# Router gates as three bf16 parts, and the first stage's gate rows made inside the loop

## The chip, the cores and the metric

The program runs on one core of a Trainium2 chip. TensorE (PE) does the matmuls and its weight loads run beside them (PEld), VectorE (DVE) and ScalarE (ACT) work on SBUF and PSUM, GpSimd (POOL) on SBUF alone, SyncE (SP) issues transfers. The metric is the device time of one execution in microseconds, as the median of several runs. Before the change it was 2449.61 us (three runs, 2448.64 to 2454.67).

## The reference

A two-layer token model on 128 images with 128 text tokens each, 146 tokens per sequence and 64 channels. Cut to what the change touches:

```python
# stage 1: 6 experts, top 2
rh = relu(features @ router_w1 + router_b1)
expert_logits = softmax(rh @ router_w2 + router_b2)
top_w, top_i = top_k(expert_logits, 2)
routing_weights = softmax(top_w)
h1 = relu(einsum('bsd,edh->bseh', features, expert_w1) + expert_b1)
h2 = relu(einsum('bseh,ehf->bsef', h1, expert_w2) + expert_b2)
expert_out = einsum('bsef,efo->bseo', h2, expert_w3) + expert_b3
combined = sum(expert_out[top_i] * routing_weights)
# stage 2: 8 experts, top 2
weights = sum(tp[..., None] * one_hot(ti, 8))
for e in range(8):
    hh = silu(flat @ w1[e].T) * (flat @ w3[e].T)
    out = out + weights[:, e:e + 1] * (hh @ w2[e].T)
```

Around them stand a tokenizer, a linear attention, a time mixing and a softmax attention, and a normalisation pass ahead of each. The change touches the two expert stages, the choice of experts ahead of each, and the loading and preparing of constants at the start.

## The kernel before, in words

Activations are held with channels on partitions: two sequences' 64 channels fill the 128 partitions ("half" 0 and 1), and the 9344 columns are cut into 19 tiles of 492 (the last 488). Each engine has its program written out in order; semaphores tie them together. The program is a chain of blocks, and in each block every engine runs its own loop.

**Choosing the experts** (`choose_experts`, L920 to L1027) is a chain of VectorE operations, each waiting for the one before. At its end L1026 casts the gates to fp32r (a rounded fp32 that TensorE takes) and L1027 (recorded as L988) makes what the rounding left; both stand side by side in `gates`.

**First expert stage** (`experts0`, L1030). GpSimd copies a tile's gates into `gf` (L1146), TensorE turns them by four transposes (`gate_rows`, L1059), ScalarE copies the rows to `gt` as fp32r (`gate_out`, L1118). All 19 tiles are turned before the main loop begins. The main loop has 57 steps, three per tile (c = 0, 1, 2), each for two experts. In a step TensorE runs, in this order:

- `first` of the next step (L1066): 64 rows by 128 columns, the two halves at once;
- `second` of this step (L1076): 64 by 64, four at once;
- `third` of the step before (L1096): 64 by 64, four at once; at c = 0 the expert bias goes ahead of it (L1091), which waits until VectorE has added the previous tile (`added`);
- `spread` of this step (L1083): two matmuls of 128 rows by 128 columns, one per expert, one after the other, which copy an expert's gate row to all partitions with the 0/1 matrix `pick0`.

VectorE's order sets much of what TensorE waits for. Per step it runs `odd_out` (L1154) and `gated` (L1162, the product of hidden values and spread gates, for which the next `third` waits). At c = 0 `add` of the previous tile (four operations, L1171) stands between them. `add` waits for the last `third` of its tile.

**Second expert stage** (`experts1`, L1184). 209 steps, 11 per tile: two pairs of up-projections (L1222, L1227), `spread` (L1237, 64 rows by 128 columns, both halves at once, fp32r), down-projection (L1247). Here the gate rows are already turned inside the loop, once per tile (L1256).

**Start.** ScalarE issues some 60 small loads (L324), then the text (L326). VectorE prepares tables (L375 to L396).

Of the kernel before, what the change touches and what calls it, by code (L numbers as in the profile page):

```python
# [31 lines left out]
D = 64  # L32
# [22 lines left out]
def constants():  # L55
# [39 lines left out]
    c0 = np.arange(E0 * 128)[None, :]  # L95
    parts["pick0"] = ((r // D == c0 % 128 // D) & (r % D < 2 * E0) & (r % D % E0 == c0 // 128)).astype(np.float32)
    c1 = np.arange(CH1 * 128)[None, :]
    parts["pick1"] = ((r % D < 2 * E1) & (r % E1 == c1 // HID)).astype(np.float32)
# [46 lines left out]
def build(nc, ap, out, stop=99):  # L145
# [42 lines left out]
    with stack:  # L188
# [22 lines left out]
        b_e3 = sbuf(stack, "b_e3", [128, D])  # L211
        pick0 = sbuf(stack, "pick0", [128, E0, 128], F32R)
# [17 lines left out]
        with ExitStack() as ctx:  # L230
# [12 lines left out]
            raw_rt = sbuf(ctx, "raw_rt", [128, E1])  # L243
            spare = sbuf(ctx, "spare", [128, SPANS["pick1"][0] - keep_w])
# [17 lines left out]
            def load_small():  # L262
# [4 lines left out]
                for h in range(2):  # L267
# [8 lines left out]
                    for n in range(2):  # L276
                        small.append((b_e3[D * h + E0 * n:D * h + E0 * n + E0, :], ap["eb3"]))
# [20 lines left out]
            with nc.Block() as block:  # L298
# [10 lines left out]
                def _(pool):  # L309
# [4 lines left out]
                    nc.gpsimd.memset(b_e3[:, :], 0.0)  # L314
# [50 lines left out]
                def _(dve):  # L365
# [12 lines left out]
                    step(nc.vector.tensor_tensor(decay[:, T:T + REM], raw_decay[:, T:T + REM], table("causal")[:, T2:T2 + REM], ALU.mult))  # L378
                    n = step(nc.vector.tensor_scalar(unmix[:, :], mix[:, :], -1.0, 1.0, ALU.mult, ALU.add))
                    dve.wait_ge(prep, n)  # L380

# [538 lines left out]
        def choose_experts(tag, logits, E, gates, weights=None):  # L920
# [8 lines left out]
            with ExitStack() as ctx:  # L929
# [16 lines left out]
                with nc.Block() as block:  # L946
# [31 lines left out]
                    def _(dve):  # L978
# [46 lines left out]
                        tt(one[:, :, :], one[:, :, :], two[:, :, :], ALU.add)  # L1025
                        chain(nc.vector.tensor_copy(gates[:, :, 0:E], one[:, :, :]))  # L1026
                        tt(gates[:, :, E:2 * E], one[:, :, :], gates[:, :, 0:E].bitcast(F32), ALU.subtract)  # L1027


        def experts0(xn, gates):  # L1030
            CH = E0 // 2
            LAG = 1
            s = signals(gate_fixed=1, gate_rows=1, gate_out=1, h1=CH, h1_out=CH, h2=CH, h2_even=CH, h2_odd=CH,
                        spread=CH, gated=CH, summed=CH, even_added=1, added=1)

            with ExitStack() as ctx:
# [4 lines left out]
                gt = sbuf(ctx, "m_gt", [128, COLS], F32R)  # L1041
                gf_zeroed = plain("m_gf_zeroed")
                H1B, H2B, SPB, OUTB = 0, 2, 4, 6
                ROWB = (4, 5, 6, 7)
# [5 lines left out]
                with nc.Block() as block:  # L1050

                    @block.tensor
                    def _(pe):
                        def gate_rows(t):
                            pe.wait_ge(s["gate_fixed"].sem, s["gate_fixed"].at(t))
                            pe.wait_ge(s["gate_out"].sem, s["gate_out"].at(t - 4))
                            g = wide(t) // 4
                            for n in range(4):
                                mm = nc.tensor.transpose(bank[ROWB[t % 4]][:, n * g:n * g + g],  # L1059
                                                         gf[0:g, t % 2, n, :, :].rearrange("p b e -> p (b e)"), table("eye")[0:g, 0:g])  # L1060
# [871 lines left out]
```

## Time and profile before

| what | value |
|---|---|
| median of 3 runs | 2449.61 us |
| profiled execution, its own time | 2443.07 us |
| its span, first to last instruction | 2441.3 us |
| granted TensorE clock, mean of the span | 0.953 |
| PE busy | 2156.9 us, 88% |
| DVE busy | 1744.1 us, 71% |
| ACT busy | 1243.5 us, 51% |
| POOL busy | 218.7 us, 9% |

The profiled execution lies 6.5 us under the median of the runs. A PE row in the trace starts when the group's weight load starts; a matmul's end is modelled, so intervals from start to start are safer than durations. `x4` in a PE row counts matmul instructions: an fp32 matmul is two of them.

### The profile page before, as it was taken

To read this page: it belongs to the slowest core of one execution; us is meant where nothing else is said; L and a number is where in the kernel's file an instruction comes from. 1 tells how busy PE (TensorE), PEld (TensorE's weight loads), DVE (VectorE), ACT (ScalarE), POOL (GpSimd) and SP (SyncE) were. 2 spreads that over 40 slices of the span, in tenths; PEclk is the share of its full clock that TensorE was granted. 3 is DMA by queue.
4 is the path that set the end of the run, shared out by engine and by line. 5 is a ranking of instruction groups with operands and counts; after the bars stand their busy time and mean duration, and the time that the engine had idled before them with its cause. 6 is when DMAs were issued, how large, how long until landed. Compare 5 with 4: busy or idle time off the path is not lost. (4 is left out here: it accounts for less than half of the span.)

```text
span 2441.3 us, 51859 instructions
## 1 busy us (share of the span) xinstructions
PE 2156.9 (88%) x21282; PEld 1119.2 (46%) x21282; DVE 1744.1 (71%) x2146; ACT 1243.5 (51%) x2341; POOL 218.7 (9%) x246
## 2 busy tenths in 40 slices
PE   4799999999987699988877999996679999999999
PEld 2356666666653322236634666664423333333333
DVE  0377777777755466649987888885577777777777
ACT  1655555555555444464365888887423333333332
POOL 0011111111110000001141111110000000000000
PEclk8799999999998799999997999998589999999999
DMA  8000000000000000000000000000100000000000
GB/s 269 1 2 2 2 2 2 2 2 2 2 2 1 1 1 1 1 0 3 3 1 1 2 2 2 2 2 1 41 1 9 9 9 5 9 9 9 9 5 13
DMA packets 10250, 26.92 MB, mean 11 GB/s; under 512 B 4896, under 2 KB 7968, under 8 KB 8992
## 3 DMA queue, kind: packets, MB, share of 16 engines
q1 hardware_dynamic: 5328, 16.46, 1.9%
q10 hardware_dynamic: 4688, 7.15, 1.2%
q8 instruction: 171, 2.80, 0.5%
q14 instruction: 63, 0.52, 0.1%
HBM read 18.81 MB, written 4.78 MB: 10 GB/s over the span
## 5 line engine op out<-in xcount | busy, mean ns | idle before, releaser
L1284 ACT ACTIVATE e_silu<-banks 128x984 f32<-128x984 f32 (+3 forms) x209 | 206.9, 990 | 429.1 <-PE banks L1222 427.6
L1311 DVE TENSOR_TENSOR e_prod<-banks,e_silu 128x984 f32<-128x984 f32 (+3 forms) x209 | 247.0, 1182 | 141.0 <-ACT e_silu L1284 132.4
L855 DVE TENSOR_TENSOR a_sc<-banks,const 128x1168 f32<-128x1168 f32 x128 | 175.5, 1371 | 150.0 <-PE banks L702 150.0
L1315 DVE TENSOR_TENSOR e_hg<-banks,e_prod 128x984 f32<-128x984 f32 (+3 forms) x209 | 247.0, 1182 | 7.3
L1222 PE MATMUL banks<-normed,e_w 64*128 64x492 f32 (+2 forms) x836 | 228.8, 624 | 0.0
L1247 PE MATMUL banks<-e_hg,e_w 128*64 128x492 f32 (+2 forms) x836 | 218.3, 601 | 0.7 <-DVE e_hg L1315 0.7
L1227 PE MATMUL banks<-normed,e_w 64*128 64x492 f32 (+2 forms) x836 | 207.6, 573 | 0.3 <-DVE e_prod L1311 0.3
L1684 ACT ACTIVATE s_pr<-s_pr,s_mx 128x128 f32<-128x128 f32 x512 | 156.6, 392 | 18.0 <-DVE s_mx L1745 18.0
L715 PE MATMUL banks<-a_sc,a_xt 128*64 128x292 f32 x1024 | 154.1, 421 | 0.8 <-ACT a_gs L796 0.8
L779 ACT ACTIVATE a_relu<-banks 128x584 f32<-128x584 f32 x128 | 84.1, 657 | 108.1 <-PE banks L671 105.1
L840 POOL TENSOR_TENSOR a_qn<-a_q,a_di 128x584 f32<-128x584 f32 x64 | 91.3, 1427 | 496.3 <-ACT a_di L790 496.3
L796 ACT COPY a_gs<-banks 128x584 f32<-128x584 f32 x128 | 83.8, 655 | 95.1 <-PE banks L720 95.1
L1222 PEld LDWEIGHTS banks<-normed,e_w 64*128 64x128 f32 (+1 forms) x836 | 61.7, 181 | 149.8 <-issue 149.4
L1123 ACT ACTIVATE m_h<-banks,b_e 128x984 f32<-128x984 f32 (+1 forms) x57 | 61.6, 1080 | 130.2 <-PE banks L1066 130.2
L452 PE MATMUL banks<-n_sq,const 128*128 128x492 f32 (+1 forms) x190 | 111.2, 671 | 17.2 <-POOL n_sq L546 11.9
L1227 PEld LDWEIGHTS banks<-normed,e_w 64*128 64x128 f32 (+1 forms) x836 | 79.6, 184 | 94.5 <-issue 51.3
L1237 PE MATMUL banks<-e_gt,e_pick 64*128 64x492 f32 (+1 forms) x418 | 121.0, 573 | 0.2
L686 PE MATMUL banks<-a_qk,const 128*128 128x292 f32 x256 | 80.3, 437 | 30.6 <-ACT a_xt L783 30.1
L698 PE MATMUL banks<-a_qn,a_k 32*128 32x146 f32 x2048 | 100.7, 311 | 6.5 <-POOL a_qn L840 5.0
L589 DVE TENSOR_TENSOR normed<-banks,n_rstd 128x492 f32<-128x492 f32 (+1 forms) x57 | 38.2, 670 | 94.2 <-ACT n_rstd L520 94.2
L671 PE MATMUL banks<-normed,w_kq 64*128 64x292 f32 x512 | 100.5, 470 | 2.5 <-ACT a_xt L783 1.7
L457 PE MATMUL banks<-resid,const 128*128 128x492 f32 (+1 forms) x152 | 80.9, 621 | 24.6 <-PEq L179 20.6
(234 smaller groups left out, 4046.0 us busy)
## 6 DMA issues: line engine op xcount, KB each, us to landing
image<-in_x SPq DMA_DIRECT2D x4, 2048.0 KB, 16.4
out_h<-resid SPq DMA_DIRECT2D x18, 246.0 KB, 2.1
resid<-in_txt ACTq DMA_DIRECT2D x1, 4096.0 KB, 20.0
e_w<-in_w SPq DMA_DIRECT2D x4, 340.0 KB, 5.3
w_tok<-in_wtok SPq DMA_DIRECT2D x2, 400.0 KB, 5.1
spare<-in_const ACTq DMA_DIRECT2D x1, 713.0 KB
c_raw_pick<-in_const SPq DMA_DIRECT2D x1, 704.0 KB, 7.6
const<-in_const ACTq DMA_DIRECT2D x1, 701.0 KB
```

The costliest lines, as they stand in the source:

```text
L452: nc.tensor.matmul(bank[SUM[u]][:, 0:wide(t)], table("mean"), sq[:, u, 0:wide(t)], start=True, stop=True).then_inc(s["summed"].sem, 1)
L698: nc.tensor.matmul(bank[SCB + r][:, b * T:b * T + T], k[head(r), u, c, b, p * T:p * T + 128], qn[head(r), u, c, b, p * T:p * T + T], start ...
L715: nc.tensor.matmul(bank[GB_ + b][half(hh), 0:W], xt[:, u, 0, p, half(b)], sc[:, ring, hh:4:2, b * T:b * T + T], start=True, stop=False, sk ...
L855: nc.vector.tensor_tensor(sc[:, ring, :, :], psum[:, SCB:SCB + 4, 0:W], table("causal")[:, 0:W].unsqueeze(1).broadcast_to([128, 4, W]), AL ...
L1222: mm = nc.tensor.matmul(bank[AB + b][0:n, 0:w], w1[half(b), 128 * c:128 * c + n], xn[half(b), span(t)], start=True, stop=True)
L1227: mm = nc.tensor.matmul(bank[BB + b][0:n, 0:w], w3[half(b), 128 * c:128 * c + n], xn[half(b), span(t)], start=True, stop=True)
L1237: mm = nc.tensor.matmul(bank[SPB + b][:, 0:w], pick1[half(b), c, :], gt[half(b), t % 2, 0:w], start=True, stop=True)
L1247: mm = nc.tensor.matmul(bank[OUTB[t % 2]][half(b), 0:w], w2[0:n, c, :], hg[0:n, q, b, 0:w], start=(c == 0), stop=(c == CH1 - 1))
L1284: nc.scalar.activation(silu[0:n, :, 0:w], psum[0:n, AB:AB + 2, 0:w], ACT.Silu).then_inc(s["silu"].sem, 1)
L1311: nc.vector.tensor_tensor(prod[0:n, :, 0:w], psum[0:n, BB:BB + 2, 0:w], silu[0:n, :, 0:w], ALU.mult).then_inc(s["product"].sem, 1)
L1315: nc.vector.tensor_tensor(hg[0:n, at % RING, :, 0:w], psum[0:n, SPB:SPB + 2, 0:w], prod[0:n, :, 0:w], ALU.mult).then_inc(s["gated"].sem, 1)
L1684: last = nc.scalar.activation(pr[:, p, h, b, :], pr[:, p, h, b, :], ACT.Exp, bias=mx[:, p, h, b:b + 1])
```

## The change

1. `choose_experts` writes the gates as plain fp32; the cast and the subtraction at its end are gone.
2. In both expert stages GpSimd now makes three bf16 parts per tile (a part, what it leaves, the part of that, and the last rest): six operations with three waits between them, where one copy was.
3. `gt`, `pick0`, `pick1` and the expert bias are bf16. The bias is held as three bf16 parts, made by five small VectorE operations at the start and loaded by three small transfers per half instead of two. `pick0` has half as many columns.
4. In the first stage the gates of an expert pair lie in separate halves of the partitions, so `spread` takes 64 rows for each of the two experts, in different halves of the array.
5. In the first stage the rows are no longer turned for all tiles ahead of the loop. Tile 0 is turned ahead of it; tile t + 1 is turned in tile t at c = 1, between `second` and the bias. The turned rows go to the bank that `spread` uses, so the transposes wait for `gated` of (t, 0), and `spread` of (t, 1) waits for ScalarE's copy.
6. The bias takes three bf16 matmuls per half.

On PE, the head of the first expert stage and its first tile, before (m_gf holds the gates to be turned, m_gt the turned rows, L1076 is `second`, L1096 `third`):

```order
L1059 MATMUL banks<-const,m_gf 128x123 x72
L1059 MATMUL banks<-const,m_gf 128x122 x4
L1066 MATMUL banks<-normed,w_e 128x492 x4
L1076 MATMUL banks<-m_h,w_e 64x492 x4
L1083 MATMUL banks<-m_gt,pick 128x492 x2
L1066 MATMUL banks<-normed,w_e 128x492 x2
L1076 MATMUL banks<-m_h,w_e 64x492 x4
L1091 MATMUL banks<-m_gt,b_e 64x492 x2
L1096 MATMUL banks<-m_hg,w_e 64x492 x4
L1083 MATMUL banks<-m_gt,pick 128x492 x2
```

The same place on PE now (L1067 are the transposes, L1102 the bias, L1107 `third`, L1093 `spread`):

```order
L1067 MATMUL banks<-const,m_gf 128x123 x4
L1074 MATMUL banks<-normed,w_e 128x492 x4
L1084 MATMUL banks<-m_h,w_e 64x492 x4
L1093 MATMUL banks<-m_gt,pick 128x492 x2
L1074 MATMUL banks<-normed,w_e 128x492 x2
L1084 MATMUL banks<-m_h,w_e 64x492 x4
L1067 MATMUL banks<-const,m_gf 128x123 x4
L1102 MATMUL banks<-m_gt,b_e 64x492 x6
L1107 MATMUL banks<-m_hg,w_e 64x492 x4
L1093 MATMUL banks<-m_gt,pick 128x492 x2
```

Seventy-two of the 76 transposes left the head; four stand in each tile but the last, ahead of the bias. On PE with its waits, that place in a tile now:

```order
L1067 MATMUL banks<-const,m_gf 128x123 [waits gated,gate_fixed]
L1067 MATMUL banks<-const,m_gf 128x123 x3
L1102 MATMUL banks<-m_gt,b_e 64x492 [waits added]
L1102 MATMUL banks<-m_gt,b_e 64x492 x5
L1107 MATMUL banks<-m_hg,w_e 64x492 [waits gated]
L1107 MATMUL banks<-m_hg,w_e 64x492 x3
L1093 MATMUL banks<-m_gt,pick 128x492 [waits gate_out,gated]
```

The bias, which waited for `added` alone, now stands behind a wait for `gated`.

```diff
-                        tt(one[:, :, :], one[:, :, :], two[:, :, :], ALU.add)
-                        chain(nc.vector.tensor_copy(gates[:, :, 0:E], one[:, :, :]))
-                        tt(gates[:, :, E:2 * E], one[:, :, :], gates[:, :, 0:E].bitcast(F32), ALU.subtract)
+                        tt(gates[:, :, :], one[:, :, :], two[:, :, :], ALU.add)
...
                         def gate_rows(t):
                             pe.wait_ge(s["gate_fixed"].sem, s["gate_fixed"].at(t))
-                            pe.wait_ge(s["gate_out"].sem, s["gate_out"].at(t - 4))
+                            pe.wait_ge(s["gated"].sem, s["gated"].at(t - 1, 0))
...
                         def spread(t, c):
                             pe.wait_ge(s["gated"].sem, s["gated"].at(t, c - 1))
+                            rows_out = t + 1 if c > 0 and t + 1 < NT else t
+                            pe.wait_ge(s["gate_out"].sem, s["gate_out"].at(rows_out))
                             for e in range(2):
-                                mm = nc.tensor.matmul(bank[SPB + e][:, 0:wide(t)], pick0[:, 2 * c + e, :], gt[:, span(t)],
+                                mm = nc.tensor.matmul(bank[SPB + e][:, 0:wide(t)], pick0[half(e), c, :], gt[half(e), t % 2, 0:wide(t)],
...
-                                for b in range(2):
-                                    nc.tensor.matmul(bank[OUTB + b][0:D, 0:wide(t)], b_e3[half(b), :],
-                                                     gt[half(b), span(t)].bitcast(F32), start=True, stop=False)
+                                for n in range(3):
+                                    for b in range(2):
+                                        nc.tensor.matmul(bank[OUTB + b][0:D, 0:wide(t)], b_e3[half(b), n, :],
+                                                         gt[half(b), t % 2, 0:wide(t)], start=(n == 0), stop=False)
...
-                        for t in range(NT):
-                            gate_rows(t)
-                        pe.wait_ge(s["gate_out"].sem, s["gate_out"].at(NT - 1))
+                        gate_rows(0)
                         first(0, 0)
                         for at in range(ALL + LAG):
...
+                            if at < ALL - CH and at % CH == 1:
+                                gate_rows(at // CH + 1)
...
-                            nc.gpsimd.tensor_copy(gf[:, t % 2, :, :, 0:2 * E0],
...
+                            nc.gpsimd.tensor_copy(part[:, 0, :, :, :], g).then_inc(s["gate_part"].sem, 1)
+                            pool.wait_ge(s["gate_part"].sem, s["gate_part"].at(t, 0))
+                            nc.gpsimd.tensor_copy(third_of(0), twice(part[:, 0, :, :, :]))
+                            nc.gpsimd.tensor_tensor(left[:, :, :, :], g, part[:, 0, :, :, :], ALU.subtract).then_inc(s["gate_part"].sem, 1)
+                            pool.wait_ge(s["gate_part"].sem, s["gate_part"].at(t, 1))
+                            nc.gpsimd.tensor_copy(part[:, 1, :, :, :], left[:, :, :, :]).then_inc(s["gate_part"].sem, 1)
+                            pool.wait_ge(s["gate_part"].sem, s["gate_part"].at(t, 2))
+                            nc.gpsimd.tensor_copy(third_of(1), twice(part[:, 1, :, :, :]))
+                            nc.gpsimd.tensor_tensor(third_of(2), twice(left[:, :, :, :]), twice(part[:, 1, :, :, :]),
+                                                    ALU.subtract).then_inc(s["gate_part"].sem, 1)
...
-                gt = sbuf(ctx, "e_gt", [128, 2, WIDE], F32R)
+                gt = sbuf(ctx, "e_gt", [128, 2, WIDE], BF16)
```

## Rows read from the trace of the kernel before

**Rows 1.** Busy time by stretch: us, busy us (instructions) by engine, PEclk, DMA share, GB/s
```profile
822.26:1058.96 236.70, 224.10 (x1330) 65.24 (x1330) 157.98 (x190) 95.66 (x114) 0.00 (x0) 0.99 0.00 1
...
824.80:828.20 3.40, 3.40 (x13) 0.42 (x11) 0.00 (x0) 1.08 (x1) 0.00 (x0) 0.50 0.00 0
```

**Rows 2.** Timeline, VectorE, one tile of the first stage: start us, us, group [idle before]
```profile
936.16 2.73 DVE L1171 TENSOR_TENSOR resid<-banks,resid 64x492 f32<-64x492 f32 x4
938.93 1.18 DVE L1162 TENSOR_TENSOR m_hg<-banks,m_h 128x984 f32<-128x984 f32 x1
942.07 1.18 DVE L1162 TENSOR_TENSOR m_hg<-banks,m_h 128x984 f32<-128x984 f32 x1 [1.32 <-PE banks L1083]
948.24 0.66 DVE L1171 TENSOR_TENSOR resid<-banks,resid 64x492 f32<-64x492 f32 x1
```

**Rows 3.** Timeline, TensorE, the same tile
```profile
938.96 1.04 PE L1091 MATMUL banks<-m_gt,b_e 64*64 64x492 f32 x4 [0.21 <-DVE resid L1171]
940.17 1.05 PE L1096 MATMUL banks<-m_hg,w_e 64*64 64x492 f32 x8 [0.17 <-DVE m_hg L1162]
941.15 0.71 PE L1083 MATMUL banks<-m_gt,pick 128*128 128x492 f32 x2
941.79 1.10 PE L1066 MATMUL banks<-normed,w_e 64*128 64x492 f32 x4
942.82 1.06 PE L1076 MATMUL banks<-m_h,w_e 64*64 64x492 f32 x8
```

**Rows 4.** Timeline, TensorE, one step of the second stage
```profile
2102.55 0.99 PE L1227 MATMUL banks<-normed,e_w 64*128 64x492 f32 x4
2103.20 0.57 PE L1237 MATMUL banks<-e_gt,e_pick 64*128 64x492 f32 x2
2103.70 1.05 PE L1247 MATMUL banks<-e_hg,e_w 128*64 128x492 f32 x4
2104.67 1.09 PE L1222 MATMUL banks<-normed,e_w 64*128 64x492 f32 x4
2105.60 0.58 PE L1227 MATMUL banks<-normed,e_w 64*128 64x492 f32 x2
```

**Rows 5.** Instructions of line L1118: count, ns min/median/max, first and last start, forms
```profile
L1118 ACT CAST m_gt<-banks x19: 565/568/571, 811.2 to 821.6; 128x492 fp32r<-128x492 f32 x18, 128x488 fp32r<-128x488 f32 x1
```

**Rows 6.** Timeline, TensorE, transposes inside the second stage's loop
```profile
2079.74 0.64 PE L1256 MATMUL banks<-const,e_gf 123*128 123x123 f32 x4
2080.31 1.10 PE L1222 MATMUL banks<-normed,e_w 64*128 64x492 f32 x4
```

**Rows 7.** Timeline, heads of the first and the second stage
```profile
810.06 11.55 PE L1059 MATMUL banks<-const,m_gf 123*128 123x123 f32 x76 [31.11 <-POOL m_gf L1146]
822.26 1.10 PE L1066 MATMUL banks<-normed,w_e 64*128 64x492 f32 x4 [0.65 <-ACT m_gt L1118]
1787.29 0.70 PEld L1256 LDWEIGHTS banks<-const,e_gf 123*128 123x128 f32 x4 [36.98 <-POOL e_gf L1294]
1788.30 0.51 PEld L1222 LDWEIGHTS banks<-normed,e_w 64*128 64x128 f32 x4 [0.31 <-issue]
```

**Rows 8.** Groups of GpSimd instructions: line, operation, count | busy us, mean ns
```profile
L831 POOL TENSOR_TENSOR a_xr<-normed,const 128x128 f32<-128x128 f32 x32 | 13.8, 432 | 0.1
L1146 POOL COPY m_gf<-gates 123x96 f32<-123x96 f32 x19 | 5.0, 267 | 6.2 <-PE banks L1059 6.2
```

**Rows 9.** Timeline, ends of the two choices of experts
```profile
804.73 0.64 DVE L1026 CAST gates<-c_one 123x912 fp32r<-123x912 f32 x1
805.40 1.11 DVE L988 TENSOR_TENSOR gates<-c_one,gates 123x912 fp32r<-123x912 f32 x1
1782.17 0.79 DVE L1026 CAST gates<-c_one 123x1216 fp32r<-123x1216 f32 x1
1783.00 1.43 DVE L988 TENSOR_TENSOR gates<-c_one,gates 123x1216 fp32r<-123x1216 f32 x1
```

**Rows 10.** Timeline, start of the program, ScalarE's transfers
```profile
30.18 0.85 ACTq L324 DMA_DIRECT2D b_e<-in_eb  x2
```

More of the change, by code:

```diff
@@ L94, in constants @@
     r = np.arange(128)[:, None]
[L95 to L96 removed]
+    c0 = np.arange(E0 // 2 * 128)[None, :]
+    parts["pick0"] = ((r % D < 6 * E0) & (r % D // (3 * E0) == c0 % 128 // D)
+                      & (r % D % E0 == c0 // 128 * 2 + r // D)).astype(np.float32)
     c1 = np.arange(CH1 * 128)[None, :]
[L98 removed]
+    parts["pick1"] = ((r % D < 3 * E1) & (r % E1 == c1 // HID)).astype(np.float32)
     at, spans = 0, {}
@@ L275, in load_small @@
                     small.append((w_e3[rows, :, :], ap["ew3"]))
-                    for n in range(2):
-                        small.append((b_e3[D * h + E0 * n:D * h + E0 * n + E0, :], ap["eb3"]))
+                    for n in range(3):
+                        at = D * h + (3 * h + n) * E0
+                        small.append((raw_b3[at:at + E0, 0, :], ap["eb3"]))
                     for n in range(2):
@@ L1040, in experts0 @@
                 gf = sbuf(ctx, "m_gf", [GROUP, 2, 4, 2, D])
-                gt = sbuf(ctx, "m_gt", [128, COLS], F32R)
+                part = sbuf(ctx, "m_part", [GROUP, 2, 4, 2, E0], BF16)
+                left = sbuf(ctx, "m_left", [GROUP, 4, 2, E0])
+                gt = sbuf(ctx, "m_gt", [128, 2, WIDE], BF16)
                 gf_zeroed = plain("m_gf_zeroed")
                 H1B, H2B, SPB, OUTB = 0, 2, 4, 6
-                ROWB = (4, 5, 6, 7)
                 ALL = NT * CH
@@ L1117, in gate_out @@
                             act.wait_ge(s["gate_rows"].sem, s["gate_rows"].at(t))
-                            nc.scalar.copy(gt[:, span(t)], bank[ROWB[t % 4]][:, 0:wide(t)]).then_inc(s["gate_out"].sem, 1)
+                            act.wait_ge(s["spread"].sem, s["spread"].at(t - 2, CH - 1))
+                            nc.scalar.copy(gt[:, t % 2, 0:wide(t)], bank[SPB][:, 0:wide(t)]).then_inc(s["gate_out"].sem, 1)
                         def first_out(t, c, q):
@@ L1130, in even_out @@
                                                  bias=b_e2[:, 2 * c:2 * c + 1]).then_inc(s["h2_even"].sem, 1)
-                        for t in range(NT):
-                            gate_out(t)
+                        gate_out(0)
                         first_out(0, 0, 0)
@@ L1138, in _ @@
                             even_out(*divmod(at, CH), at % 2)
+                            if at < ALL - CH and at % CH == 1:
+                                gate_out(at // CH + 1)
                     @block.gpsimd
@@ L1145, in _, with third_of, twice @@
                             pool.wait_ge(s["gate_rows"].sem, s["gate_rows"].at(t - 2))
-                            nc.gpsimd.tensor_copy(gf[:, t % 2, :, :, 0:2 * E0],
-                                                  gates[:, 8 * t:8 * t + 8, :].bitcast(F32).rearrange("p (b j) e -> p j b e", b=2)
-                                                  ).then_inc(s["gate_fixed"].sem, 1)
+                            g = gates[:, 8 * t:8 * t + 8, :].rearrange("p (b j) e -> p j b e", b=2)
+                            def third_of(n):
+                                rows = gf[:, t % 2, :, :, 0:6 * E0].rearrange("p j h (b k) -> p j h b k", b=2)
+                                return rows[:, :, :, :, n * E0:n * E0 + E0]
+                            def twice(values):
+                                return values.unsqueeze(2).broadcast_to([GROUP, 4, 2, 2, E0])
+                            nc.gpsimd.tensor_copy(part[:, 0, :, :, :], g).then_inc(s["gate_part"].sem, 1)
[8 more added lines that the diff above has]
+                                                    ALU.subtract).then_inc(s["gate_part"].sem, 1)
+                            pool.wait_ge(s["gate_part"].sem, s["gate_part"].at(t, 3))
+                            pool.sem_inc(s["gate_fixed"].sem, 1)
                     @block.vector
@@ L1194, in experts1 @@
                 gf = sbuf(ctx, "e_gf", [GROUP, 4, 2, D])
-                gt = sbuf(ctx, "e_gt", [128, 2, WIDE], F32R)
+                part = sbuf(ctx, "e_part", [GROUP, 2, 4, 2, E1], BF16)
+                left = sbuf(ctx, "e_left", [GROUP, 4, 2, E1])
+                gt = sbuf(ctx, "e_gt", [128, 2, WIDE], BF16)
                 gf_zeroed = plain("e_gf_zeroed")
@@ L1293, in _ @@
                             pool.wait_ge(s["gate_rows"].sem, s["gate_rows"].at(t - 1))
-                            nc.gpsimd.tensor_copy(gf[:, :, :, 0:2 * E1],
-                                                  gates[:, 8 * t:8 * t + 8, :].bitcast(F32).rearrange("p (b j) e -> p j b e", b=2)
-                                                  ).then_inc(s["gate_fixed"].sem, 1)
+                            g = gates[:, 8 * t:8 * t + 8, :].rearrange("p (b j) e -> p j b e", b=2)
+                            nc.gpsimd.tensor_copy(part[:, 0, :, :, :], g).then_inc(s["gate_part"].sem, 1)
+                            pool.wait_ge(s["gate_part"].sem, s["gate_part"].at(t, 0))
+                            nc.gpsimd.tensor_copy(gf[:, :, :, 0:E1], part[:, 0, :, :, :])
+                            nc.gpsimd.tensor_tensor(left[:, :, :, :], g, part[:, 0, :, :, :], ALU.subtract).then_inc(s["gate_part"].sem, 1)
+                            pool.wait_ge(s["gate_part"].sem, s["gate_part"].at(t, 1))
+                            nc.gpsimd.tensor_copy(part[:, 1, :, :, :], left[:, :, :, :]).then_inc(s["gate_part"].sem, 1)
+                            pool.wait_ge(s["gate_part"].sem, s["gate_part"].at(t, 2))
+                            nc.gpsimd.tensor_copy(gf[:, :, :, E1:2 * E1], part[:, 1, :, :, :])
+                            nc.gpsimd.tensor_tensor(gf[:, :, :, 2 * E1:3 * E1], left[:, :, :, :], part[:, 1, :, :, :],
+                                                    ALU.subtract).then_inc(s["gate_part"].sem, 1)
+                            pool.wait_ge(s["gate_part"].sem, s["gate_part"].at(t, 3))
+                            pool.sem_inc(s["gate_fixed"].sem, 1)
                     @block.vector
```

28 lines of the change are left out of this document (18 added, 10 removed).

## The prediction

> **What bounds the kernel now.** I read the busy time by stretch first, then the timeline of one tile of the first expert stage, engine by engine, then one step of the second stage, then what lies ahead of both loops. The reader is to see four things.
>
> The first stage's loop takes 236.7 us for 19 tiles with TensorE busy 224.1 of it [rows 1], yet TensorE doesn't set its pace alone. VectorE starts `add` at 936.16, runs 2.73 us, then `gated` from 938.93 for 1.18 us, until 940.11 [rows 2]. TensorE's `third` starts at 940.17, at its end [rows 3]. From there TensorE runs without a pause through two more `third`, and when the last one is done the next `add` starts, at 948.24 [rows 2]. So a tile is a circle of 12.08 us: 3.95 us on VectorE, 8.07 us on TensorE, 0.06 us between. In the VectorE part TensorE has only the bias to do, at 938.96 [rows 3], and then it waits: the bias costs nothing now.
>
> Second, the lengths. 492 columns at the granted full clock, 2.4 GHz, are 0.205 us a pass. An fp32 group of four passes is 0.82 us; L1222 to L1227 is 0.93 [rows 4], so an exposed weight load of 128 columns adds some 0.11 (of 64 columns half of that, an estimate). From L1227 at 2102.55 to L1247 at 2103.70 are 1.15 us [rows 4]: 0.82 for L1227, and 0.33 for the fp32r `spread` and the change to another shape. That leaves one pass for `spread` and about 0.1 for the change. fp32r already runs in one pass. In the first stage `third` to `spread` is 0.98 (load 0.05, four passes, change 0.1) and `spread` to `first` 0.64, for a load, two passes one after the other and a change [rows 3].
>
> Third, the first stage turns 76 tiles of gates from 810.06 until its first `first` at 822.26 [rows 7]: 12.20 us in which no main work runs.
>
> Fourth, both choices of experts end with a cast and a subtraction on VectorE that nothing covers [rows 9].
>
> **The change, part by part.**
>
> Head of the first stage. It keeps one set of four transposes. The second stage has just that: 1787.29 to 1788.30 at the low clock, 1.01 us [rows 7]. So −12.20 + 1.01 = −11.2. GpSimd must first make three parts of tile 0: four copies and two subtractions where one copy was. A copy of 96 elements takes 0.27, a subtraction of 128 elements 0.43 [rows 8]; for 48 to 96 elements I take 0.35. That is 4 x 0.27 + 2 x 0.35 = 1.8, with four hand-overs of 0.05 less some overlap of neighbours 1.9, less the copy that was: +1.6. No row shows a bf16 cast or runs of six elements on GpSimd; the bounds are +1.0 (all overlap) and +3.5 (twice the time). Sum −9.6. In later tiles these 2 us lie beside 12 us of main work.
>
> The circle in the first stage. The transposes come after `gated`, and the bias stands behind them. In the second stage four transposes with load and change take 2079.74 to 2080.31, 0.57 us [rows 6]. The bias, three bf16 passes, is 0.62; its load takes the place of the one that `third` had. So `third` starts 1.19 us later than now. That is the step which turns the gain: bias and transposes, hidden or out of the loop before, both enter the circle. Against that, `spread` takes one pass instead of two and has the shape of `first`, so that `first` streams on with its load hidden, as L1222 into L1227 does for its second half. From `spread` to `second` it is now 0.64 + 1.03 = 1.67 [rows 3]; then 0.11 + 0.205 + 0.82 + 0.1 = 1.23. Two of the three lie on the circle: −0.88. The circle grows by 0.31 us, in tiles 1 to 17: +5.3. Tile 18 has no transposes, and its bias hides again: between −0.4 and −0.88, take −0.6. Tile 0 has no `add` ahead of it: one set of transposes, three shorter `spread`, a shorter bias, part of it waiting for ScalarE; take −0.7. Loop: +4.0.
>
> What is late next. ScalarE's copy of the rows takes 0.57 [rows 5], while bias and `third` take 1.44: spare about 0.75 us. `gated` starts 0.91 us after `spread` starts [rows 2, 3], of which one pass goes; it ends some 0.2 us before `second` does. Both hold. No row shows a bf16 matmul: bounded by the fp32r pass (0.205) and the four passes of fp32 (0.82), I take fp32r, the nearest row.
>
> "TensorEngine Tiling (Array Packing)" of the Trainium skill, section Key Properties, says that a change of tiling mode drains TensorE. The 0.1 us at each change [rows 4] agrees. By the rule the transposes pay for two changes where the bias alone pays for none that counts; without the drain the transposes would be 0.1 to 0.15 us cheaper and the loop some 2 us shorter.
>
> Choice of experts. 804.73 to 806.51 and 1782.17 to 1784.43 [rows 9], with the gaps ahead −1.8 and −2.3.
>
> Second stage. The loop has the same passes, and `spread` has its load under L1227. I take 0 for 209 steps; the 0.02 us that 1.15 − 0.82 − 0.205 − 0.1 leaves unexplained bounds it at −4, a drain that bf16 might bring is a rival below. Its head pays the GpSimd parts: +1.6 (+1.0 to +3.5).
>
> Start. Two more small transfers on ScalarE's queue at 0.43 each [rows 10] are +0.9; the table behind them is shorter by 384 columns of 128 rows, which gives some back: +0.5 (0 to +0.9). The five small VectorE operations end long before the text has landed.
>
> Sum: −9.6 + 4.0 − 1.8 − 2.3 + 1.6 + 0.5 = −7.6. The profiled execution would go from 2443.07 to 2435.5. It lies 6.5 us under the median of the runs; off the median of 2449.61 the same difference gives **2442.0 us**.
>
> **The rivals.**
>
> *Quick bf16 loads.* The load ahead of `spread` shrinks from 0.11 towards nothing: up to 0.11 x 2 x 18 = 4 us; with most of that and a little in the second stage −3.5, time 2438.5. For it: in the first stage that load stays exposed, as every `spread` follows a group of another shape [rows 3]. Against it: no bf16 load in this trace. "TensorE: Matmul & The Clock Gate" of the Trainium skill, section Weight-path perf modes, has a fast weight load for 128 weights that are not fp32, read as four chunks at once; by that the load would nearly vanish, and the time would be that 2438.5.
>
> *The head gives back less.* The clock was low again from 824.80 to 828.20 while the loop started [rows 1]. If the loop starts cold, without 76 transposes ahead of it, and stays so for another 3.4 us, that is up to +1.7; GpSimd's parts at the dear end are +1.9 twice. Time about 2447, no change that can be told.
>
> *bf16 and fp32 side by side drain the array* (slower). If TensorE empties when it goes from bf16 to fp32, as it does between shapes, each bf16 group pays about 0.1 plus a load of 0.11: in the first stage at bias to `third` and at two `spread`, 0.6 x 17 = +10, in the second stage at L1227 to `spread`, 209 x 0.2 = +42. Time about 2494; it decides from 0.04 us per step of the second stage on. Against it: fp32 to fp32r, also a change of passes, shows no gap [rows 4].
>
> **How the numbers follow.** A measurement of this kernel tells from no change what is over about 0.3%, 7.3 us. Forecast 45%, quick loads 20%, head gives back less 27%, drain 8%. The forecast lies at that bound, so half of its chance counts as faster and half as within; quick loads are faster nearly always; the third is within; the drain is slower. With the runs' own spread: faster 0.45, same 0.46, slower 0.09. Range 2434 to 2450, from quick loads with all of the second stage's bound to the third rival at its dearest; the drain is left out.
>
> **What would show it.** The timeline of a first-stage tile: transposes right at the end of `gated`, then bias, then `third` without a pause, start of `add` to start of `add` 12.4 us, `spread` to `second` 1.23. The first `first` about 3.0 us after the first GpSimd operation on the gates. The second stage's step unchanged at 3.05. It would be wrong if the circle is shorter than now, if a gap stands between `spread` and `first`, or if the step of the second stage moves by over 0.02 us.

## The result

The changed kernel takes 2462.05 us (16 runs, 2454.78 to 2466.72), the kernel before took 2452.86 in the same series (16 runs, 2444.84 to 2459.94): a ratio of 1.004, 95% interval 1.0027 to 1.0052. It is slower by 0.4%, some 9 us. The forecast was 2442.0, with a range that ended at 2450: wrong in sign, and outside the range. One execution of the runs below, 2511.90 us of the kernel before with its bias late, fell in a slower state (granted clock 0.902) and is left out of that kernel's ratio; its other six took 2468.12 to 2475.16.

| | before | after |
|---|---|---|
| profiled execution, its own time | 2443.07 us | 2454.78 us |
| its span | 2441.3 us | 2452.7 us |
| granted TensorE clock, mean | 0.953 | 0.943 |
| PE busy | 2156.9 us | 2139.5 us |
| POOL busy | 218.7 us | 265.7 us |

TensorE has 17 us less to do and the span is 11.4 us longer. The busy time by stretch says where: the whole loop of the first stage, then two short stretches inside it (us, busy us (instructions) of PE, PEld, DVE, ACT, POOL, then PEclk, DMA share, GB/s). It answers to [rows 1].

```profile
812.76:1074.20 261.44, 219.66 (x1441) 71.70 (x1440) 158.00 (x190) 106.28 (x133) 26.92 (x105) 0.89 0.00 1
846.70:850.10 3.40, 3.40 (x19) 1.03 (x19) 0.17 (x1) 0.57 (x1) 1.54 (x6) 0.50 0.00 0
955.90:959.30 3.40, 3.40 (x18) 1.08 (x16) 0.22 (x1) 0.57 (x1) 1.54 (x6) 0.50 0.00 0
```

The loop's granted clock is 0.89; in [rows 1] it was 0.99. Before, the clock was at 1.2 GHz in this loop once, for 3.4 us at its start. Now it falls to 1.2 GHz 14 times, 3.4 us each; in the two falls shown TensorE is busy all through. The loop lasts 261.44 us where it lasted 236.70.

The timeline of TensorE shows what stands ahead of a fall. First a tile with a fall (the one from 955.90), and below it a tile without; L1084 is `second`, L1067 the transposes, L1102 the bias, L1107 `third`, L1093 `spread`, L1074 `first`; two short groups of bias and `third` ahead of 957.57 and of 889.10 are left out. It answers to [rows 3].

```profile
952.54 1.06 PE L1084 MATMUL banks<-m_h,w_e 64*64 64x492 f32 x8
955.63 0.78 PE L1067 MATMUL banks<-const,m_gf 123*128 123x123 f32 x4 [2.04 <-DVE m_hg L1193]
956.34 1.03 PE L1102 MATMUL banks<-m_gt,b_e 64*64 64x492 bf16 x4
957.57 1.85 PE L1107 MATMUL banks<-m_hg,w_e 64*64 64x492 f32 x6
959.36 0.38 PE L1093 MATMUL banks<-m_gt,pick 64*128 64x492 bf16 x2
...
887.91 0.61 PE L1067 MATMUL banks<-const,m_gf 123*128 123x123 f32 x4 [2.04 <-DVE m_hg L1193]
888.45 0.60 PE L1102 MATMUL banks<-m_gt,b_e 64*64 64x492 bf16 x4
889.10 0.99 PE L1107 MATMUL banks<-m_hg,w_e 64*64 64x492 f32 x6
890.02 0.38 PE L1093 MATMUL banks<-m_gt,pick 64*128 64x492 bf16 x2
890.24 0.99 PE L1074 MATMUL banks<-normed,w_e 64*128 64x492 f32 x4
```

TensorE is through with `second`, then idles 2.04 us in one piece until `gated` lets the transposes go. In [rows 3] that time was broken up by the bias: 0.21 us idle ahead of it and 0.17 behind. In the upper tile the bias and `third` behind the idle stretch take nearly twice as long (1.03 against 0.60, 1.85 against 0.99), as the clock is at half. All 14 falls begin between 0.1 us before and 1.2 us after the end of such an idle stretch.

VectorE waits for that (answers to [rows 2]; L1202 is `add`, L1193 `gated`):

```profile
951.53 2.73 DVE L1202 TENSOR_TENSOR resid<-banks,resid 64x492 f32<-64x492 f32 x4
954.30 1.18 DVE L1193 TENSOR_TENSOR m_hg<-banks,m_h 128x984 f32<-128x984 f32 x1
959.95 1.18 DVE L1193 TENSOR_TENSOR m_hg<-banks,m_h 128x984 f32<-128x984 f32 x1 [3.83 <-PE banks L1093]
```

From start of `add` to start of `add` are 18 intervals. Fourteen have a fall and take 13.80 to 13.88 us, three have none and take 12.24, and the last, without transposes, takes 10.72. Before they were 12.07 to 12.09, the last 11.36. So a fall costs 1.6 us, and 14 of them 22.6: more than the whole loss.

### The profile page after: what moved, and what is told of

It is laid out like the page before. It is cut to its first block and busy times, and to the rows that moved or that the text cites. A ratio compares the mean times of both kernels' runs of the same rounds, so it can differ in the third digit from the quotient of the medians.

```text
span 2452.7 us, 52242 instructions
## 1 busy us (share of the span) xinstructions
PE 2139.5 (87%) x21320; PEld 1097.7 (45%) x21320; DVE 1740.6 (71%) x2146; ACT 1243.9 (51%) x2341; POOL 265.7 (11%) x436
## 5 line engine op out<-in xcount | busy, mean ns | idle before, releaser
L1280 PE MATMUL banks<-e_hg,e_w 128*64 128x492 f32 (+2 forms) x836 | 218.3, 601 | 0.7 <-DVE e_hg L1358 0.7
L1260 PE MATMUL banks<-normed,e_w 64*128 64x492 f32 (+2 forms) x836 | 208.0, 574 | 0.4 <-DVE e_prod L1354 0.3
L1260 PEld LDWEIGHTS banks<-normed,e_w 64*128 64x128 f32 (+1 forms) x836 | 79.5, 184 | 94.6 <-issue 50.8
L1193 DVE TENSOR_TENSOR m_hg<-banks,m_h 128x984 f32<-128x984 f32 (+1 forms) x57 | 67.4, 1183 | 72.8 <-PE banks L1093 72.2
```

What stands on the lines that cost most here:

```text
L1260: mm = nc.tensor.matmul(bank[BB + b][0:n, 0:w], w3[half(b), 128 * c:128 * c + n], xn[half(b), span(t)], start=True, stop=True)
L1280: mm = nc.tensor.matmul(bank[OUTB[t % 2]][half(b), 0:w], w2[0:n, c, :], hg[0:n, q, b, 0:w], start=(c == 0), stop=(c == CH1 - 1))
```

## The experiments

Ten runs. Each is told by its edit, the expectation on record, and the reading.

**Bias first.** The changed kernel, with the bias back ahead of the transposes, where it waits for `added` alone.

```diff
                             if at < ALL:
                                 second(*divmod(at, CH), at % 2)
+                            if at >= LAG and (at - LAG) % CH == 0:
+                                bias((at - LAG) // CH)
                             if at < ALL - CH and at % CH == 1:
                                 gate_rows(at // CH + 1)
                             if at >= LAG:
                                 third(*divmod(at - LAG, CH), (at - LAG) % 2)
```

> The changed kernel with one edit: in the first stage the three bias matmuls per half go ahead of the transposes, so that they run while VectorE still works on gated, as before the change. Same work, same number of instructions. Gap theory (the clock falls because TensorE now stands idle 2.04 us at one stretch in every tile, since the bias no longer fills part of it): granted clock full through the loop, every tile 12.24 - 0.62 = about 11.6 us from add to add, none at 13.9; the program about 14 x 1.6 + 17 x 0.6 = 33 us under the changed one, 2429 us. Work theory (the tile holds too little matmul work or work of the wrong kind, transposes and bf16, wherever it stands): the clock keeps falling in most tiles, tiles near 13.2 us, program about 2450 us.

Measured 2424.92 us (2423.25 to 2426.03), ratio to before 0.9902 (0.9863 to 0.9941). TensorE's timeline, one tile (here L1101 is the bias), and the loop by stretch:

```profile
937.16 1.05 PE L1084 MATMUL banks<-m_h,w_e 64*64 64x492 f32 x8
938.95 0.81 PE L1101 MATMUL banks<-m_gt,b_e 64*64 64x492 bf16 x6 [0.73 <-DVE resid L1205]
940.25 0.61 PE L1067 MATMUL banks<-const,m_gf 123*128 123x123 f32 x4 [0.50 <-DVE m_hg L1196]
940.80 1.06 PE L1108 MATMUL banks<-m_hg,w_e 64*64 64x492 f32 x8
```

```profile
813.90:1042.90 229.00, 201.05 (x1441) 62.42 (x1440) 157.99 (x190) 106.29 (x133) 26.93 (x105) 0.98 0.00 1
```

The idle time is 0.73 and 0.50 us with the bias between. No fall is left in the loop behind its cold start, and the tiles take 11.64 to 11.66 us (the last 10.72). Moving six matmuls by one place turns a loss of 9 us into a gain of 28 (24 by the ratio). Not all of that is the clock: beside the 22.6 us of falls, 17 tiles are each 0.58 us shorter than the changed kernel's tile without a fall, together 9.9 us, as the bias no longer stands in the circle.

**Bias twice.** Order and work of the changed kernel stay, but the bias is also run once ahead of the transposes, as a filler that the second bias overwrites.

```diff
+                            if at >= LAG and (at - LAG) % CH == 0:
+                                bias((at - LAG) // CH, whole=False)
                             if at < ALL - CH and at % CH == 1:
                                 gate_rows(at // CH + 1)
```

> The changed kernel with the bias matmuls run twice: once as a filler ahead of the transposes, in the gap, and again in their place behind them, where they overwrite the first. It only adds work. Gap theory: the clock stays full, every tile takes the 12.24 us that the undisturbed tiles of the changed kernel take, the program is about 14 x 1.6 = 23 us under the changed one, 2439 us, although it does more. Theory that transposes or bf16 in the loop bring the clock down: tiles still at 13.9 us in most places, time as the changed kernel, 2462 us. Theory that the order alone (bias behind gated) costs the time and not the clock: 2462 us as well.

Measured 2441.22 us (2425.24 to 2446.41), ratio 0.9948 (0.9923 to 0.9974). TensorE's two waits in one tile, with the filler between them, and the loop by stretch:

```profile
943.58 0.81 PE L1101 MATMUL banks<-m_gt,b_e 64*64 64x492 bf16 x6 [0.73 <-DVE resid L1207]
944.89 0.61 PE L1067 MATMUL banks<-const,m_gf 123*128 123x123 f32 x4 [0.50 <-DVE m_hg L1198]
```

```profile
812.76:1050.10 237.34, 212.60 (x1555) 70.05 (x1554) 155.35 (x186) 106.28 (x133) 26.92 (x105) 0.98 0.00 1
```

Each of 17 tiles takes 12.24 us (12.21 the last of them), exactly what a tile of the changed kernel takes without a fall, and in these tiles the clock does not fall. More work, 21 us less time: what the changed kernel lost in its loop was the clock. The time lies near the forecast's 2442.0, but that is partly luck: the kernel before took 2452.46 in this series, where the forecast stood on 2449.61, so a gain of 7.6 us was forecast and one of 11.2 measured, and the ten executions spread over 21 us.

**Before, bias late.** The kernel before, its bias held back behind `gated`.

```diff
                                 pe.wait_ge(s["added"].sem, s["added"].at(t - 1))
+                                pe.wait_ge(s["gated"].sem, s["gated"].at(t, 0))
                                 for b in range(2):
```

> The kernel before with one added wait: in the first stage the fp32 bias matmuls wait for gated too, as third behind them does. No bf16, no transposes in the loop, the same work. Gap theory: the bias (0.82 us and its load) comes onto the circle and the idle stretch of TensorE grows to some 1.6 us, the granted clock falls in tiles of the first stage, tiles of 12.9 us where it is full and above 14 where it falls; program 30 to 45 us over before, 2483 to 2498 us. Theory that it needs transposes or bf16: clock stays full, all tiles at 12.9 us, program 18 x 0.85 = 15 us over before, 2468 us.

Measured 2471.27 us, ratio 1.0085 (1.0058 to 1.0112). There is one idle stretch per tile again, of 1.51 us:

```profile
958.01 1.05 PE L1076 MATMUL banks<-m_h,w_e 64*64 64x492 f32 x8
960.58 0.63 PE L1092 MATMUL banks<-m_gt,b_e 64*64 64x492 f32 x2 [1.51 <-DVE m_hg L1163]
```

No fall followed. All tiles take 12.96 to 13.00 us (the last 12.26), 0.91 more than before, about the length of the bias. The falls that were expected here did not come: an idle stretch in one piece, of 1.51 us, is not enough by itself.

**Rows in the bank of `first`.** Bias and transposes both inside the idle time. The transposes write to the bank of `first`, which is free there, in place of that of `spread`, and no longer wait for `gated`.

```diff
-                            pe.wait_ge(s["gated"].sem, s["gated"].at(t - 1, 0))
+                            pe.wait_ge(s["h1_out"].sem, s["h1_out"].at(t - 1, CH - 1))
...
-                                mm = nc.tensor.transpose(bank[SPB][:, n * g:n * g + g],
+                                mm = nc.tensor.transpose(bank[SPB if t == 0 else H1B][:, n * g:n * g + g],
...
                             pe.wait_ge(s["h1_out"].sem, s["h1_out"].at(t, c - 1))
+                            if t > 0 and c == 0:
+                                pe.wait_ge(s["gate_out"].sem, s["gate_out"].at(t))
```

> The changed kernel with bias ahead, and the transposes too moved into the gap: they write the bank that first uses, once ScalarE has read it (h1_out of the tile's last step), and first of the next tile waits for ScalarE's copy of the rows. Both bias and transposes are then off the circle. Gap theory: clock full, tile 12.24 - 0.62 - 0.57 = about 11.05 us, the program 33 + 17 x 0.57 = 43 us under the changed one, 2419 us, under both kernels. Work theory: the clock falls in most tiles, tiles near 12.6 us, program about 2440 us.

Measured 2423.24 us (2414.66 to 2424.98), ratio 0.9889 (0.9846 to 0.9932). A tile (L1102 the bias, L1109 `third`):

```profile
931.80 0.61 PE L1067 MATMUL banks<-const,m_gf 123*128 123x123 f32 x4 [0.29 <-ACT m_h L1139]
932.34 0.81 PE L1102 MATMUL banks<-m_gt,b_e 64*64 64x492 bf16 x6
933.45 1.05 PE L1109 MATMUL banks<-m_hg,w_e 64*64 64x492 f32 x8 [0.30 <-DVE m_hg L1197]
```

Tiles take 11.02 us, 0.64 less than with the bias first, and no fall is in the loop. The first stage's TensorE work spans 216.7 us against 227.2 with the bias first (before 246.1, changed 259.7). Of those 10.5 us the profiled execution as a whole keeps 0.9 (a span of 2422.7 us against 2423.6). The rest is given back later: TensorE's work in the softmax attention lasts 399.7 us against 396.9, and in the normalisation pass behind it 64.6 against 56.0. The stretch 1656.00 to 1775.40 of this kernel, and of that with the bias first, in busy time by stretch:

```profile
1656.00:1775.40 119.40, 74.74 (x264) 50.49 (x266) 57.13 (x84) 46.14 (x70) 4.58 (x14) 0.50 0.09 21
```

```profile
1656.00:1775.40 119.40, 68.17 (x338) 45.69 (x338) 62.90 (x92) 54.63 (x94) 4.58 (x14) 0.62 0.09 21
```

Here the clock is at 1.2 GHz through the whole stretch, there it falls for good only at 1698.20. That stage's code is the same in both; why the clock falls earlier was not tried. The second trace of this kernel, from the run below, has the same stretch at 1.2 GHz, from 1656.60.

**The same again**, in more rounds.

> The same kernel as the run rows_h1b (bias and transposes both inside the idle stretch), timed in more rounds. Idle-stretch theory: 2423 again, 1.1% under the kernel before, tiles of 11.02 us and no fall of the clock inside the loop. If the earlier four runs were lucky: up to 2435.

Measured 2425.14 us (2419.25 to 2425.63), ratio 0.9904 (0.9879 to 0.9928), tiles of 11.02. It beats both kernels. That it beats the kernel with the bias first is not shown: their times lie within 2 us.

**No rows in the loop.** Is it the idle stretch, or the transposes of 123 columns behind it? Here the loop has the stretch without the transposes; the bias itself waits for `gated`. The kernel leaves out the rows of all tiles but the first: tile 0's serve every tile, and GpSimd makes parts for it alone, so its output is not the model's.

```diff
                                 pe.wait_ge(s["added"].sem, s["added"].at(t - 1))
+                                pe.wait_ge(s["gated"].sem, s["gated"].at(t, 0))
...
-                            if at < ALL - CH and at % CH == 1:
-                                gate_rows(at // CH + 1)
```

> The changed kernel without transposes in its loop: tile 0's turned rows serve all tiles (so the later tiles' gates aren't their own), GpSimd makes parts for tile 0 alone, and the bias still waits for gated. The idle stretch of 2.04 us stays, the 0.57 us of transposes behind it go. Idle-stretch theory: falls in most tiles, 11.7 us a tile without and 13.3 with one, time about 2452. Rival (it takes the transposes behind the idle stretch): no falls, every tile 11.7 us, time about 2430.

Measured 2451.04 us (2434.97 to 2457.37), ratio 1.0008 (0.9982 to 1.0033), as the idle-stretch theory had it. The timeline of one tile with a fall, and the busy time by stretch at the first fall:

```profile
947.84 0.74 PE L1102 MATMUL banks<-m_gt,b_e 64*64 64x492 bf16 x4 [2.04 <-DVE m_hg L1189]
948.72 1.91 PE L1107 MATMUL banks<-m_hg,w_e 64*64 64x492 f32 x6
```

```profile
845.80:849.20 3.40, 3.40 (x14) 0.96 (x14) 1.18 (x1) 0.56 (x1) 0.00 (x0) 0.50 0.00 0
```

Fourteen falls in 18 intervals, 13.28 to 13.34 us with one (the last 12.28) and 11.7 without. So the falls need no transposes in the loop.

**Before, longer idle.** To the kernel with the late bias one VectorE operation of 0.73 us is added ahead of `add`, a repetition of `odd_out`.

```diff
+                            if t > 0 and c == 0:
+                                dve.wait_ge(s["h2"].sem, s["h2"].at(t, c))
+                                nc.vector.tensor_scalar(h2[:, at % 2, 1, 0:wide(t)], bank[H2B + 1][:, 0:wide(t)],
+                                                        b_e2[:, 2 * c + 1:2 * c + 2], 0.0, ALU.add, ALU.max).then_inc(s["spare"].sem, 1)
+                                dve.wait_ge(s["spare"].sem, s["spare"].at(t - 1))
                             odd_out(t, c, at % 2)
```

> The kernel before, with its bias behind gated as in the run before_bias_late, and one VectorE operation of 0.73 us (odd_out of a tile's first step) done twice ahead of add. TensorE's idle stretch per tile, 1.51 us in that run, becomes about 2.2 us; nothing but fp32 work stands around it. Idle-stretch theory (an idle stretch of some 2 us by itself is followed by a fall of the clock): falls of 3.4 us in most tiles, tiles of 13.7 us without and some 15.3 with one, time about 2505. Rival (it takes the transposes behind the idle stretch as well): no falls, every tile 13.7 us, time about 2485.

Measured 2487.0 us (2477.83 to 2488.01), ratio 1.0154 (1.0125 to 1.0184). The stretch is about as long as in the changed kernel, with fp32 around it (one tile, and the first fall by stretch):

```profile
970.42 0.63 PE L1092 MATMUL banks<-m_gt,b_e 64*64 64x492 f32 x2 [2.08 <-DVE m_hg L1163]
```

```profile
846.00:849.40 3.40, 3.40 (x12) 1.10 (x8) 0.03 (x1) 0.00 (x0) 0.00 (x0) 0.50 0.00 0
```

The time is the rival's, but its reason falls: two falls came (one is the row above), in intervals of 15.13 and 15.15 us among others of 13.52 to 13.58 (the last 12.25), and no transposes are near. So falls come without transposes and without bf16; but 2.08 us of idle drew them only twice, where 2.04 drew them 14 times.

**Before, longest idle.** The operation three times in all.

```diff
+                                for n in range(2):
+                                    dve.wait_ge(s["h2"].sem, s["h2"].at(t, c))
+                                    nc.vector.tensor_scalar(h2[:, at % 2, 1, 0:wide(t)], bank[H2B + 1][:, 0:wide(t)],
```

> As the run before_longer_idle, with the VectorE operation done three times in all: TensorE's idle stretch per tile grows from 2.08 to about 2.75 us, the work between two stretches stays the same fp32 work. If the length of the stretch decides whether a fall follows: falls in nearly all tiles (two of 18 at 2.08), tiles of 15.8 us, time about 2520. If something else decides (how the stretches happen to lie): again a few falls, most tiles 14.25 us, time about 2498.

Measured 2503.07 us (2497.82 to 2512.65), ratio 1.021 (1.0181 to 1.0239), between the two expectations.

```profile
963.55 0.63 PE L1092 MATMUL banks<-m_gt,b_e 64*64 64x492 f32 x2 [2.80 <-DVE m_hg L1163]
...
979.44 1.08 PE L1092 MATMUL banks<-m_gt,b_e 64*64 64x492 f32 x2 [2.80 <-DVE m_hg L1163]
```

Eight of 18 intervals have a fall, two of these falls of 6.8 us; ten have none. The longer stretch drew more falls than 2.08 us did, but not one in each tile, and fewer than 2.04 us in the changed kernel: its length alone doesn't decide.

**Bias first, longer idle.** The repeated operation in the kernel with the bias first.

> The run bias_first with the same VectorE operation of 0.73 us done twice ahead of add: TensorE idles as long per tile as in the changed kernel (some 1.9 us) but in two pieces, about 1.4 us ahead of the bias and 0.5 behind it. If the single stretch decides: no falls, tiles of 12.3 us, time about 2436. If the idle time of a tile as a whole decides: falls in most tiles, as in the changed kernel, 13.9 us, time about 2458.

Measured 2455.56 us (2449.14 to 2457.77), ratio 1.0004 (0.999 to 1.0017): near the second expectation.

```profile
938.80 0.81 PE L1101 MATMUL banks<-m_gt,b_e 64*64 64x492 bf16 x6 [1.31 <-DVE resid L1205]
940.11 0.61 PE L1067 MATMUL banks<-const,m_gf 123*128 123x123 f32 x4 [0.50 <-DVE m_hg L1196]
```

Nine of 17 intervals have a fall (13.81 to 13.88 us, the others 12.23). The idle time is in two pieces, and neither is as long as the 1.51 us that drew no fall in the kernel before with its bias late. So a filler that splits the idle time is not enough if much of it stays: the longest piece alone doesn't decide either. Side by side:

| kernel | idle per tile, us | tile without a fall, us | intervals with a fall |
|---|---|---|---|
| kernel before | 0.21 + 0.17 | 12.08 | none |
| rows in the bank of `first` | 0.29 + 0.30 | 11.02 | none |
| rows ahead (below) | 0.73 + 0.40 | 11.02 | none |
| bias first | 0.73 + 0.50 | 11.66 | none |
| bias twice | 0.73 + 0.50 | 12.24 | none |
| before, bias late | 1.51 | 12.99 | none |
| bias first, longer idle | 1.31 + 0.50 | 12.23 | 9 of 17 |
| changed kernel | 2.04 | 12.24 | 14 of 17 |
| no rows in the loop | 2.04 | 11.7 | 14 of 18 |
| before, longer idle | 2.08 | 13.56 | 2 of 18 |
| before, longest idle | 2.80 | 14.33 | 8 of 18 |

The kernels with up to 1.51 us of idle per tile had no falls in these intervals, those from 1.81 on all had some. That orders these traces, one of each kernel; as the kernels also differ in the length of a tile and in the work between the stretches, it is not shown that the sum of the idle time is what decides. How many falls they have does not follow from it: that stays open.

**Rows ahead.** The change without its part 5: the rows of all tiles are turned ahead of the loop as before, now from three bf16 parts.

```diff
-                gt = sbuf(ctx, "m_gt", [128, 2, WIDE], BF16)
+                gt = sbuf(ctx, "m_gt", [128, COLS], BF16)
...
-                        gate_rows(0)
+                        for t in range(NT):
+                            gate_rows(t)
+                        pe.wait_ge(s["gate_out"].sem, s["gate_out"].at(NT - 1))
                         first(0, 0)
```

> The change without its part 5: the rows of all 19 tiles are turned ahead of the loop, from gates in three bf16 parts, and the bias again waits for added alone. In the loop the bias fills part of the idle stretch: about 1.4 us left, no falls, tiles of 11.0 us. If GpSimd's parts set the pace of the head (six operations a tile, some 2 us), TensorE's first main work starts about 40 us after the choice, against 6.15 in the changed kernel: time about 2459. If TensorE sets it as it did before (0.64 us a tile), the head costs 9.6 us more than in the changed kernel: time about 2433.

Measured 2450.06 us (2437.24 to 2458.94), ratio 1.0007 (0.9981 to 1.0033). TensorE at the head, and the loop by stretch:

```profile
811.86 1.08 PE L1068 MATMUL banks<-const,m_gf 123*128 123x123 f32 x4 [30.90 <-POOLq L1176]
813.76 1.08 PE L1068 MATMUL banks<-const,m_gf 123*128 123x123 f32 x4 [0.82 <-POOLq L1176]
...
847.79 2.01 PE L1075 MATMUL banks<-normed,w_e 64*128 64x492 f32 x4 [0.66 <-ACT m_gt L1128]
```

```profile
847.79:1064.90 217.11, 190.79 (x1368) 55.15 (x1368) 157.91 (x190) 95.57 (x114) 0.00 (x0) 0.99 0.00 1
```

The sets of transposes come 1.90 us apart, at GpSimd's pace, against 0.64 before (12.20 us for 19 sets, [rows 7]). The head takes 35.93 us from the first transposes to the first `first`. The loop has tiles of 11.02 us and no falls. So the loop gains 1.06 us a tile, some 19 us, and the head gives back 23.7: with gates in three parts, turning all rows ahead of the loop gains nothing. Nor does it lose against the changed kernel (ratio 1.0007 against 1.004, with intervals that overlap): the rows inside the loop pay only once the bias stands ahead of them (0.9902). The time came out 9 us under the expectation, though the head and the tiles are as expected. The ten executions lie between 2437.24 and 2458.94, with the expected time at their upper end; what spreads them was not tried.

## Why the prediction was wrong

The step that failed is the term for the first stage's loop, +4.0: it measured +24.7. It treated the 2.04 us for which TensorE now waits in one piece as time that costs nothing, and took every duration at the full clock. "In the VectorE part TensorE has only the bias to do ... the bias costs nothing now" was right for the work. But the bias also kept the engine's idle time at 0.38 us a tile, and the change moved that cover away. [Rows 1] held the only hint: the fall at 824.80, which the prediction saw and priced as a thing of the loop's start. The term lacks 14 falls of 1.6 us, 22.6 us. The runs with the bias first and with the bias twice show it by taking the falls away. Which of the tiles get a fall stays open.

The other steps, measured in the two profiled executions:

| term | forecast, us | measured, us |
|---|---|---|
| first choice | −1.8 | −1.82 (27.00 to 25.18) |
| end of the choice to the first `first` | −9.6 | −9.60 (15.75 to 6.15) |
| loop: falls | none | +22.6 |
| loop: the rest | +4.0 | +2.1 |
| second choice | −2.3 | −2.29 (33.42 to 31.13) |
| head of the second stage | +1.6 | +1.15 (2.86 to 4.01) |
| second stage's loop | 0, bounded at −4 | −2.9 |
| start, to the first table load | +0.5 | +0.27 |

The rest of the 11.4 us is +1.9: most of it in the normalisation pass ahead of the first choice, which has a fall at 720.4 that the execution before did not have.

- *Head.* Three of GpSimd's six operations and the one set of transposes, against [rows 7, 8]:

```profile
809.92 0.22 POOL L1168 CAST m_part<-gates 123x48 bf16<-123x48 f32 x1
810.43 0.27 POOL L1171 TENSOR_TENSOR m_left<-gates,m_part 123x48 f32<-123x48 f32 x1
811.28 0.37 POOL L1176 TENSOR_TENSOR m_gf<-m_left,m_part 123x96 f32<-123x96 f32 x1
```

```profile
811.75 1.08 PE L1067 MATMUL banks<-const,m_gf 123*128 123x123 f32 x4 [30.88 <-POOLq L1179]
812.76 2.01 PE L1074 MATMUL banks<-normed,w_e 64*128 64x492 f32 x4
```

From the first part to the first `first` are 2.84 us; about 3.0 were forecast. The six operations took 1.83 us of it, up to the transposes (1.9 were forecast), at 0.22 to 0.37 us each.

- *The circle at full clock.* Forecast 12.4 us, measured 12.24. From the end of `gated` to `spread` it grew from 1.04 to 2.26 us, by 1.22 (forecast 1.19). `spread` to `second` went from 1.67 to 1.13 (forecast 1.23), twice a tile: −1.08 in place of −0.88. The 0.10 us by which it is shorter than forecast speaks for the rival of quick loads: a bf16 load of 64 x 128 takes 93 ns (median of L1093), an fp32r one 183 (median of L1237 before). "TensorE: Matmul & The Clock Gate" of the Trainium skill, section Weight-path perf modes, gives about twice as fast as measured for the fast load; the trace agrees. The rival let the load nearly vanish, which it doesn't.
- *Second stage.* The step (L1260, L1270 `spread`, L1280 down-projection; answers to [rows 4]):

```profile
2118.64 0.99 PE L1260 MATMUL banks<-normed,e_w 64*128 64x492 f32 x4
2119.47 0.37 PE L1270 MATMUL banks<-e_gt,e_pick 64*128 64x492 bf16 x2
2119.77 1.05 PE L1280 MATMUL banks<-e_hg,e_w 128*64 128x492 f32 x4
```

  From L1260 to L1280 are 1.13 us where there were 1.15. From start to start of L1260 the 190 steps without transposes take 3.034 us (median; 3.047 before), the 18 with them 3.60 against 3.62: together 2.7 of the 2.9 us by which the loop is shorter, inside the bound. The rival of a drain between bf16 and fp32 (slower by 0.2 a step) is out. The time ended on its side, but by a mechanism that was not among the rivals.
- *The loop starts cold*: it did. The clock was at 1.2 GHz until 819.4, and tile 0 took 17.28 us from the first `first` to its `add`, against 17.25 before; the −0.7 forecast for it did not come.

"TensorE: Matmul & The Clock Gate" of the Trainium skill, section HAM oscillation — how this bites in real kernels, tells of a loop whose wait in each tile brings the clock down again in each; its waits are about 3 to 5 us. The same happened here at shorter waits, and here the measurement decides: 2.04 us between stretches of dense work were followed by a fall in 14 of 17 intervals, and 1.81 us in two pieces in 9 of 17. The wait that the bias gets was a reason for a rival of its own, with the clock falling in the loop's tiles; the prediction had none.

## What to carry to other kernels

Work that costs nothing because it lies in an engine's waiting time may still keep that engine's clock up; before it is moved, write down how long TensorE then idles per tile, and price the loop at the lower clock as well. Where an instruction gets a new wait, put what doesn't need that wait ahead of it in program order: here six bias matmuls, moved by one place, were worth 37 us (2462.05 to 2424.92), most of it clock. And read the gain in the stage it was made in: two kernels whose first stage differed by 10 us ended at the same time.

## What the runs showed of the hardware

- TensorE's granted clock fell from 2.4 to 1.2 GHz for 3.4 us within 1.2 us of the end of an idle stretch of 2.04 us, in 14 of 17 tiles of the changed kernel; with the bias first and a longer idle time, 1.31 and 0.50 us in two pieces were followed by falls in 9 of 17. I had taken only long waits, such as that for the choice, to cost clock.
- GpSimd takes 1.90 us for the six operations on 48 to 96 elements a partition of a tile, 0.22 to 0.37 us each.
- The same code of softmax attention and the normalisation pass behind it took 452.9 us (396.9 + 56.0) in one kernel and 464.3 (399.7 + 64.6) in another; in the stretch compared above the granted clock was 0.62 and 0.50.
